# Layer 2 of a four-layer image kernel: small convolutions in one run per layer, coarse filters made on 128 partitions

**Profile.** The page is one execution under the profiler, slowest core; times in us unless marked ns, Lnnn a source line. Parts: engine busy times, 40 slices in busy tenths (PEclk is TensorE's granted clock), DMA queues, the critical chain, the costliest instruction groups (busy, mean ns, idle before and its releaser), DMA issues. The chain is left out here.

```text
span 980.7 us, 12746 instructions; the slowest of 8 cores (961.7 to 980.7 us)
## 1 busy us (share of the span) xinstructions
PE 812.0 (83%) x4514; PEld 637.5 (65%) x4514; DVE 658.9 (67%) x1034; ACT 380.5 (39%) x606; POOL 352.9 (36%) x253
## 2 busy tenths in 40 slices
PE   0388899799955779999999675699679997699995
PEld 0376699799942667778777554589224443599982
DVE  2768729639335978889997663210789997299616
ACT  3477838735008982443222212111631111387000
POOL 0000000000000006888888461700588875384005
PEclk9979899899967899999999797795889999699888
DMA  9000000000081100000000000600701112200006
GB/s 189 2 1 1 1 1 1 1 1 1 1 183 51 35 1 1 1 0 1 1 1 2 0 1 1 214 5 1 251 25 42 42 42 47 110 2 1 2 1 172
DMA packets 26464, 35.16 MB, mean 36 GB/s; under 512 B 4929, under 2 KB 22561, under 8 KB 24770
## 3 DMA queue, kind: packets, MB, share of 16 engines
q1 hardware_dynamic: 24626, 33.87, 12.8%
q10 hardware_dynamic: 1776, 0.47, 0.3%
HBM read 25.94 MB, written 4.19 MB: 31 GB/s over the span
## 5 line engine op out<-in xcount | busy, mean ns | idle before, releaser
L1150 POOL TENSOR_TENSOR b_ACC<-b_ACC,b_PROD 128x1016 f32<-128x1016 f32 (+3 forms) x69 | 154.4, 2237 | 419.9 <-DVE b_PROD L1284 409.5
L321 ACT ACTIVATE a_D<-a_LINE,a_COORD 128x512 f32<-128x512 f32 x192 | 119.4, 711 | 49.3 <-PE a_P L389 32.3
L1118 PE MATMUL b_P<-b_G,b_W3P 128*128 128x512 f32 (+1 forms) x300 | 96.8, 405 | 13.8 <-DVE b_PROD L1284 7.9
L389 PEld LDWEIGHTS a_P<-a_D 128*128 128x128 f32 x768 | 92.5, 197 | 20.0 <-DVE a_D L543 14.9
L543 DVE TENSOR_SCALAR a_D<-a_D 128x1024 f32<-128x1024 f32 x96 | 66.3, 691 | 57.7 <-ACT a_D L321 57.7
L389 PE MATMUL a_P<-a_D 128*128 128x128 f32 x768 | 97.3, 284 | 6.6 <-DVE a_D L543 5.2
L406 PE MATMUL a_P<-lines,a_XT 128*128 128x128 f32 x768 | 90.9, 283 | 11.3 <-DVE lines L549 11.3
L406 PEld LDWEIGHTS a_P<-lines,a_XT 128*128 128x128 f32 x768 | 90.4, 200 | 12.4 <-issue 12.4
L1798 DVE TENSOR_TENSOR WP<-d_P,g_G 128x512 f32<-128x512 f32 x144 | 90.7, 684 | 5.0 <-PE d_P L1722 4.3
L1761 POOL TENSOR_TENSOR WP<-WP 128x512 f32<-128x512 f32 x64 | 80.7, 1272 | 20.8 <-DVE WP L1798 19.8
L1734 PE MATMUL d_P<-WP,ident 128*128 128x512 f32 x160 | 82.6, 600 | 0.3 <-POOL WP L1761 0.3
(11 more groups left out here) (311 smaller groups left out, 1394.2 us busy)
## 6 DMA issues: line engine op xcount, KB each, us to landing
WP<-in_w_pairs_dram SPq DMA_DIRECT2D x4, 2080.0 KB, 13.3
WP<-in_blocks_dram SPq DMA_DIRECT2D x12, 384.0 KB, 9.7
a_D<-in_x_dram SPq DMA_DIRECT2D x8, 512.0 KB, 14.0
lines<-in_x_dram SPq DMA_DIRECT2D x8, 512.0 KB, 14.7
lines<-lines SPq DMA_DIRECT2D x128, 32.0 KB, 3.4
out_dram<-lines SPq DMA_DIRECT2D x4, 1024.0 KB, 6.0
a_XT<-in_interp_dram SPq DMA_DIRECT2D x1, 768.0 KB, 7.1
b_ACC<-in_w_dram SPq DMA_DIRECT2D x1, 576.0 KB, 4.5
```

The lines of the kernel that those rows point to most:

```text
L321: ins = nc.scalar.activation(D[:, g % UN, m].rearrange("p r w -> p (r w)"), LINE[:, m].rearrange("p r w -> p (r w)"), ACT.Abs, bias=COORD[ ...
L389: mm = nc.tensor.matmul(P[:, ROWS[g % 4], 128 * r:128 * r + 128], D[:, g % UN, 0, r, :], D[:, g % UN, 1, r, :], start=True, stop=True)
L1118: mm = nc.tensor.matmul(P[:, 2 + 2 * (s % 2) + u, 0:m * W], W3P[:, w, t, :], (G, GL)[g][:, r0 + TR * u:r0 + TR * u + m, 1:1 + W], start=i ...
L1150: nc.gpsimd.tensor_tensor(acc(p)[:, rr, cc], acc(p)[:, rr, cc], part, ALU.add).then_inc(added, 1)
```

**Timings so far.**

| | us |
|---|---|
| median of 3 runs | 981.76 (981.71 to 982.36) |
| the profiled execution | 982.51, its span 980.7 on core 5 |
| spans of the eight cores | 961.7 to 980.7 |
| first matmul of the first 16x16 convolution, from the span's start | 658.42 |
| first matmul of the coarse filters | 690.29 |
| first matmul that upsamples a filter | 723.03 |
| last VectorE sum of a tile (L1783) starts | 826.42 |

**Computes.**

```python
y = _avgpool(x, 4)                                  # 64 x 32 x 32
y = _block(y, blk1_w1, blk1_b1, blk1_w2, blk1_b2)   # 3 residual blocks: 3x3 conv, leaky relu, 3x3 conv, + x
y = _maxpool(y, 2)                                  # 64 x 16 x 16
y = _block(y, blk2_w1, blk2_b1, blk2_w2, blk2_b2)   # 3 more, so 12 convolutions in all
wt = _conv(y, tok_w, tok_b)                         # 1x1: 9*64 filter values at each of 16 x 16 places
wt = jax.image.resize(wt, (n, ck2, hs * 8, ws * 8), method='bilinear')
for dh in range(3):                                 # a 3x3 filter of its own for each pixel and channel
    for dw in range(3):
        out = out + xp[:, :, dh:dh + h, dw:dw + w] * wr[:, :, dh * 3 + dw]
```

**Change tried.** The six convolutions on 16x16 images have one chunk with all their rows instead of two. The coarse filters are made for four or one row pairs at once (`SETS`: first row and number of pairs; the pairs of a set are on 128 partitions, the last set has one pair on 32), split there into three parts, and then copied part by part and pair by pair to their place in `WT`. For the first tile only place 0 of `WT` has to be stacked (six copies, on ScalarE and VectorE); ScalarE stacks places 1 to 8 (six copies each) between and behind the other work, and TensorE waits for place (n + 1) / 2 ahead of odd tile n. The one-pair set is made inside the loop over the tiles. The three parts of the four wide sets are held in the third quarter of `WP`, so the load of that quarter moves from the start of the phase to the ninth tile.

```diff
-    FIRST = (10, 9, 9, 8, 8, 7, 6, 5, 5, 4, 4, 3)
+    FIRST = (10, 9, 9, 8, 8, 7)
+        def runs(w):
+            return 2 if w < len(FIRST) else 1
         def chunk(w, u):
             last = tiles(w)[2] + (1 - w % 2)
+            if runs(w) == 1:
+                return 0, last
             return (0, FIRST[w]) if u == 0 else (FIRST[w], last)
...
-                for u in range(2):
+                for u in range(runs(w)):
...
-        REST = R[0:32, HR:HR + NW * TAPS * C // W, :].rearrange("p a b -> p (a b)").rearrange("p (n t c) -> p n t c", n=NW, t=TAPS)
-        MID = sb("MID", [32, NW, TAPS, C], BF16)
+        SETS = ((0, 4), (8, 4), (1, 4), (9, 4), (16, 1))
+        NSET = len(SETS)
+        LONE = NSET - 1
+        thirds = WP[:, CHP * 2:CHP * 3, :].rearrange("p n c -> p (n c)").bitcast(BF16)
+        rests = R[:, HR:HR + LONE * 2 * HALF // W, :].rearrange("p a b -> p (a b)")
...
+        def stack(copy, j, h, m):
+            a = j + 8 * h
+            i = [n for n, (first, rows) in enumerate(SETS) if a in range(first, first + 2 * rows, 2)][0]
+            at = 32 * ((a - SETS[i][0]) // 2)
+            return copy(WT[32 * m:32 * m + 32, j, :, h, :],
+                        third(i, m)[at:at + 32].rearrange("p u n -> p (u n)").rearrange("p (t c) -> p t c", c=C))
...
         def _(sp):
-            for t, src in ahead:
+            for t, src in ahead[:-1]:
                 sp.dma_start(t, src).then_inc(ahead_loaded, 16)
+            sp.wait_ge(mid_ready, LONE)
+            sp.wait_ge(low_by_dve, 2)
+            sp.wait_ge(low_by_pool, 2)
             for n in range(NT):
+                if n == 8:
+                    sp.wait_ge(stacked, 8)
+                    sp.dma_start(ahead[-1][0], ahead[-1][1]).then_inc(ahead_loaded, 16)
                 sp.wait_ge(acc_ev, n + 1)
...
         def _(act):
-            for a in range(NAP):
-                act.wait_ge(wt_done, a + 1)
-                for h in halves(a):
-                    for u, (n0, n1) in enumerate(CUT):
-                        ins = nc.scalar.activation(WT[0:32, a - 8 * h, n0:n1, h, :], filters(a, u), ACT.Copy)
-                ins.then_inc(hi_ready, 1)
-                if a >= 1:
-                    stack(a - 1)
-            stack(NAP - 1)
+            def high(i):
+                act.wait_ge(wt_done, i + 1)
+                nc.scalar.activation(third(i, 0), filters(i), ACT.Copy).then_inc(hi_ready, 1)
+            def mid(i):
+                act.wait_ge(rest_ready, i + 1)
+                nc.scalar.activation(third(i, 1), rest(i), ACT.Copy).then_inc(mid_ready, 1)
+            high(0)
+            high(1)
+            mid(0)
+            act.wait_ge(hi_ready, 2)
+            for h in range(2):
+                stack(copy, 0, h, 0).then_inc(first_high, 1)
+            mid(1)
+            for i in (2, 3):
+                high(i)
+            for i in (2, 3):
+                mid(i)
+            stack_all(1)
+            high(LONE)
+            stack_all(2)
+            mid(LONE)
             for n in range(NT):
                 square(n)
+                if n + 3 <= 8:
+                    stack_all(n + 3)
...
         def _(pe):
-            for a in range(NAP):
-                if a >= 2:
-                    gate(pe, rest_ready, a - 1, passed)
-                for u, (n0, n1) in enumerate(CUT):
-                    mm = nc.tensor.matmul(P[0:32, (2 * a + u) % 4, 0:(n1 - n0) * C], YE[:, a:a + 2, :].rearrange("p a w -> p (a w)"),
-                                          tok[:, n0 * C:n1 * C], start=True, stop=True)
+            def tokens(i):
+                first, rows = SETS[i]
+                for u in range(2):
+                    mm = nc.tensor.matmul(filters(i)[:, u], YE[:, first:first + 2 * rows, :].rearrange("p a w -> p (a w)"),
+                                          tok[:, HALF * u:HALF * u + HALF], start=True, stop=True)
                 mm.then_inc(wt_done, 1)
-            gate(pe, mid_stacked, NAP, passed)
-            gate(pe, low_ready, NAP, passed)
+            for i in range(LONE):
+                tokens(i)
+            gate(pe, first_high, 2, passed)
+            gate(pe, first_rest, 4, passed)
             for s in range(NT * TAPS + LAG):
                 if s < NT * TAPS:
                     n, t = s // TAPS, s % TAPS
                     if s >= 4:
                         gate(pe, prod_ready, s - 3, passed)
+                    if t == 0 and n % 2:
+                        gate(pe, stacked, (n + 1) // 2, passed)
+                    if s == LAG - 1:
+                        gate(pe, rest_ready, LONE, passed)
+                        tokens(LONE)
...
         def _(pool):
+            low(2)
+            low(3)
             for s in range(NT * TAPS):
                 n, t = s // TAPS, s % TAPS
+                if s == 3 * TAPS:
+                    low(LONE)
...
         def _(dve):
+            rest_of(0)
+            rest_of(1)
+            low(0)
+            low(1)
+            for h in range(2):
+                stack(v.tensor_copy, 0, h, 1).then_inc(first_rest, 1)
+            dve.wait_ge(low_by_dve, 2)
+            for h in range(2):
+                stack(v.tensor_copy, 0, h, 2).then_inc(first_rest, 1)
+            rest_of(2)
+            rest_of(3)
...
+                if s == 2 * TAPS:
+                    rest_of(LONE)
```

More of the change, by code:

```diff
@@ L1436, in tiles, with runs_to @@
             return (YP, HP, R1, S1) if w < 6 else (YQ, HQ, R2, S2)
+        def runs(w):
+            return 2 if w < len(FIRST) else 1
         def chunk(w, u):
             last = tiles(w)[2] + (1 - w % 2)
+            if runs(w) == 1:
+                return 0, last
             return (0, FIRST[w]) if u == 0 else (FIRST[w], last)
+        def runs_to(w, u, step=1):
+            return sum(runs(n) for n in range(w % step, w, step)) + u + 1
         def psum(w, u):
@@ L1469, in _ @@
                 _, h, r, n = tiles(w)
-                for u in range(2):
+                for u in range(runs(w)):
                     a, b = chunk(w, u)
-                    act.wait_ge(conv_done, 2 * w + u + 1)
+                    act.wait_ge(conv_done, runs_to(w, u))
                     got = psum(w, u)
@@ L1496, in _ @@
                     elif w % 2:
-                        gate(pe, hid_ev, w + u, passed)
+                        gate(pe, hid_ev, runs_to(w - 1, u, 2), passed)
                     else:
-                        gate(pe, sum_ev, w - 2 + u + 1, passed)
+                        gate(pe, sum_ev, runs_to(w - 1, u, 2), passed)
                     for x in range(NX):
@@ L1558, in _ @@
                     dve.wait_ge(image_cleared, 5)
-                for u in range(2):
+                for u in range(runs(w)):
                     a, b = chunk(w, u)
-                    dve.wait_ge(conv_done, 2 * w + u + 1)
+                    dve.wait_ge(conv_done, runs_to(w, u))
                     if w < NCV - 1:
@@ L1576, in _ @@
                     v.tensor_copy(U[:, :, :], U32[:, :, :]).then_inc(u_ready, 1)
-            dve.wait_ge(sum_ev, NCV)
+            dve.wait_ge(sum_ev, runs_to(NCV - 1, 0, 2))
             v.tensor_copy(YE[0:C, 0, :], YE[0:C, 1, :])
@@ L1582, in layer2_apply @@
 def layer2_apply(nc, R, WP, image, ahead, gn3):
-    NAP = S2 + 1
     GROUPS = TapGroups((2, 2, 2, 2, 1))
     NS = 8
-    NW = 4
     LAG = 5
-    CUT = ((0, 5), (5, TAPS))
+    HALF = TAPS * C // 2
     T = R[:, 0:HR, :]
@@ L1602, in sem @@
             return named("d_" + name)
-        REST = R[0:32, HR:HR + NW * TAPS * C // W, :].rearrange("p a b -> p (a b)").rearrange("p (n t c) -> p n t c", n=NW, t=TAPS)
-        MID = sb("MID", [32, NW, TAPS, C], BF16)
+        SETS = ((0, 4), (8, 4), (1, 4), (9, 4), (16, 1))
[3 more added lines that the diff above has]
+        rests = R[:, HR:HR + LONE * 2 * HALF // W, :].rearrange("p a b -> p (a b)")
+        lone_thirds = sb("lone_thirds", [32, 3 * 2 * HALF], BF16)
+        lone_rest = sb("lone_rest", [32, 2 * HALF])
         st = sb("st", [128, 16])
@@ L1633, in layer2_apply @@
         mid_ready = sem("mid_ready")
-        mid_stacked = sem("mid_stacked")
-        low_ready = sem("low_ready")
+        low_by_dve = sem("low_by_dve")
+        low_by_pool = sem("low_by_pool")
+        first_high = sem("first_high")
+        first_rest = sem("first_rest")
+        stacked = sem("stacked")
         fil_done = sem("fil_done")
@@ L1649, in bank, with wide, filters, rest @@
             return P[:, m, :].rearrange("p (r w) -> p r w", r=TR)
[L1651 to L1657, removed]
+        def wide(i):
+            return slice(0, 32 * SETS[i][1])
+        def filters(i):
+            b = 2 * min(i, 3)
+            return P[wide(i), b:b + 2, 0:HALF]
+        def rest(i):
+            flat = lone_rest[:, :] if i == LONE else rests[:, 2 * HALF * i:2 * HALF * (i + 1)]
+            return flat.rearrange("p (u n) -> p u n", u=2)
+        def third(i, m):
+            flat = lone_thirds if i == LONE else thirds
```

(49 more changed lines are left out.)

**Effect.** Change in run time: -3.6%.

| | before | after |
|---|---|---|
| median, us | 981.9 (981.71 to 982.36) | 947.21 (944.18 to 948.06 without the fourth) |
| the profiled execution | 982.51, span 980.7 | 948.06, span 946.3 |
| spans of the eight cores | 961.7 to 980.7 | 936.2 to 946.3 |

The ratio is 0.9636, with a 95% interval of 0.9611 to 0.9661: 34.7 us less by the medians. Executions with a whole die or several cores at a lower clock are inside the medians but outside the ratios, here and in the experiments: 1006.35 us of the changed kernel, 1045.1 us of the first experiment, 980.11 and 993.26 us of the second, and 994.24 us of the kernel before that was timed beside them.

A forecast was written before the change was run, and what follows sets the result against it. Both changed stretches were taken to lie wholly on the path, the convolutions bound by TensorE's record count and the tiles by VectorE. The sum was given as 981.8 - 8 (convolutions) - 17 (filters) = 956.5 us, range 948 to 965.

The forecast's parts named there:

- The step that failed: 16x16 convolutions: record count costs at half clock; each takes about 3.7 us instead of 5.1, six save 8 us.
- a return of the full clock: 16x16 convolutions: if the denser stream brought the full clock back, 8 us more saved.
- The price at half clock: 16x16 convolutions: twelve records of 144 or 128 columns at 0.22 to 0.24 us each, some 2.75 us a convolution.
- The unhidden eviction: Between the 16x16 convolutions: eviction, formerly hidden behind the second chunk, costs 0.6 to 1.3 us with hand-overs.
- The filters' head start: Coarse filters, first matmul to first upsampling one: about 10.5 us instead of 32.7, 22 less.
- The give-back: After the filters' earlier start: four costs of 1.5, 1.5, 1 and 1 us, leaving 17 us saved.
- two more splits: On VectorE before its products: 1.5 us given back.
- the wait for place 1: Six ScalarE copies for place 1 end some 18.5 us after the start: 1.5 us given back.
- the lone set: The one-pair filter set, made inside the tile loop: 1 us given back.
- a cold clock: After the filters' earlier start, a cold clock: 1 us given back.
- The way to slower that was named: Tiles: TensorE kept at half clock, four or five at twice 6.2 us, ending at 984 us; chance of slower 0.01.

The follow-up runs named there:

- the first experiment: The 16x16 convolutions in one run each, coarse filters made as before, against the kernel before: 967.25 us beside 982.45, ratio 0.9832.
- the second: The coarse filters of the changed kernel, 16x16 convolutions in two runs each as in the kernel before: ratio 0.9841 against that kernel, profiled execution 962.54 us.

**Why the prediction was right in its direction and short in its size.**

The prediction was 956.5 us, with a range of 948 to 965; the kernel took 947.21. Faster was right, and so was where: both stretches lie wholly on the path. The saving was 34.7 us where 25.3 were forecast. (The forecast subtracts 8 and 17 us from 981.8, which gives 956.8 and not 956.5.) The convolutions saved 7.6 us more than forecast and the filters 4.2 more, and stretches without a changed instruction took 2.4 us longer: about the 9.3 us between forecast and time. The main cause of the outcome is twofold: TensorE starts upsampling 9.2 us after its first filter matmul instead of 32.7, as the copies now run beside the tiles; and the 16x16 convolutions take 16.3 us instead of 31.9 on the slowest core, of which only 2.3 us come from the records saved and 13.3 from a clock that no longer falls to half.

- **The step that failed: the convolutions were priced at half clock before and after.** It forecast 3.7 us each and 8 us saved, with a return of the full clock only as an aside, worth 8 us more, if the stream were denser. The clock did return, but the stream was not busier: TensorE was busy 9.9 us of 16.3 where it had been 29.6 of 31.9. Measured: 1.00 or 0.99 on all eight cores, 15.6 us saved in the trace of the slowest core, and with the convolutions' part of the change alone 967.25 us beside 982.45. The full clock was the only case that came: in the four traces with these wide records all 32 cores had it, and in the two with the narrow ones in an unbroken stream 8 of 16. Two runs show that in this stretch it goes with the width of the records: with each wide record streamed twice, so as many as before, all cores kept 1.00 (24.5 us); with twelve records of half the width and the same pauses, all cores fell to 0.53 to 0.56 (21.8 to 22.1 us for half the work).
- **The price at half clock stays open.** The forecast took a record of 144 or 128 columns at half clock for 0.22 to 0.24 us. No run has such records at half clock. The run with half the width has 0.23 us for records of 64 and 80 columns (2.79 and 2.82 us for twelve); at full clock a record of 144 columns took 0.14 us (1.71 / 12) and a narrow one 0.11 (2.7 / 24), so width does cost, and at half clock the wide ones may have cost more than forecast. The unhidden eviction was forecast at 0.6 to 1.3 us; it stands as TensorE pauses of 0.49 and 0.93.
- **What the trace of before already had.** Cores 1, 6 and 7 ran the same 144 records in 16.3 us at clock 1.00, the other five in about 29 at half. The page of the profile shows one core, the slowest; only the other cores' stretches show that the half clock was not fixed by the code.
- **The Trainium skill on the clock.** The page "TensorE: Matmul & The Clock Gate", section "Part 1: The HAM clock gate", names a halved and a full state of the clock, set by how busy TensorE has been of late. The trace agrees with the two levels (0.50 and 1.00, so 1.2 and 2.4 GHz). The section "Why this matters for your kernels" advises against long gaps between bursts of matmuls. The pauses here, 0.49 to 0.93 us, cost no clock. But the busier stretch was the slower one here: that with 29.6 us of 31.9 busy was at half clock, and that with 9.9 of 16.3 busy, in bursts with pauses, at full; the measurement decides.
- **The filters' head start, right to 1.3 us.** Forecast 10.5 us to the first upsampling matmul and 22 saved; measured 9.21 and 23.5. On three cores whose clock stayed at 1.00 in this stretch it was 7.8; on the five others the clock was 0.81 to 0.84.
- **The give-back, too large.** Forecast 5 us: 1.5 for two more splits, 1.5 for the wait for place 1, 1 for the lone set, 1 for a cold clock. Measured 2.3 in all, from 103.39 to 105.72 us; the wait for place 1 stopped TensorE for only 0.72 and VectorE for 0.89, VectorE stood 1.18 while the lone set was multiplied, and the clock in the tiles was not lower than before (0.98). With that the filters' part is 21.2 us instead of 17.
- **What the 128 partitions bring.** With the filters made on 128 partitions but all copies ahead of the tiles, the stretch took 46.6 to 48.7 us, longer than the 32.7 before. Four wide sets and one narrow one replace 17 narrow rounds, but 48 copies of 0.69 us in a row cost 33 us; beside the tiles, where ScalarE was busy 12.4 us of 104 in the kernel before, they cost no more than the 2.3 us of the give-back.
- **The way to slower that was named** (half clock kept into the tiles) did not come: the tiles ran at 0.97 to 0.98.

The parts add up: -15.6 (convolutions), -23.5 (filters) and +2.3 (tiles) on the slowest core, with +2.0 and +0.4 in stretches without a changed instruction, give the 34.4 us by which the span fell.

**What to carry to other kernels.**

Before pricing a stretch at half clock, look at the same stretch on every core: if some cores have it at full clock, the clock is part of what a change can win or lose, and fewer, wider matmuls can win it although TensorE is then less busy, as here. When a layout step costs one engine more in total, ask only when its first result is needed; here six copies are needed at once and 48 can wait. And price a change with the slowest core's stretches, since one core at half clock sets the time of all eight.

**What the runs showed of the hardware that was not expected.**

- TensorE, busy without a break with float32 records of 96 or fewer columns, was granted 0.50 on five of eight cores in one trace and three of eight in another with the same convolutions, and 1.00 on the others. Twelve records took about 2.6 us at half clock (24 in 5.12) and 1.4 at full (24 in 2.7).
- Records of 128 and 144 columns, in bursts of 12 or 24 with pauses of 0.5 to 0.9 us, kept 1.00 or 0.99 on all cores of four traces, and so did unbroken records of 224 to 288 columns in the 32x32 convolutions (1.00 on all cores of the kernel before). With 64 and 80 columns in bursts of 12 with the same pauses all eight cores of one trace fell to half.
- In layer 3 narrow records seldom fall: 520 matmuls of 32 columns took 30.3 to 30.7 us on 54 of 56 cores, 0.059 us each, and 55.4 us on two, 0.107 each. One such core made a kernel end at 979.26 us while its other cores' spans were 942.6 to 953.6. So width alone does not settle it, and why one core falls and its neighbour does not is open; no run tried it.
